# Moving the write and the read-back of a tile's turned rows in a one-core recommendation tower

## The edit

The write of the following tile's `rows` moves from step 2 of the odd block to its step 11. The read-back moves from step 8 of that odd block to step 5 of the even block behind it, which is the tile's own first block; there it is taken for all tiles but the first. Tile 1, whose rows are turned behind block 1, is still written there, and is read in step 5 of block 2 in place of step 3.

```diff
-READ_AT = 8
+READ_AT, WRITE_AT = 5, 11
...
                     if following and not turned_behind(following):
                         if step < TURNS_AT:
                             repeat_rows(following, step + 1)
-                            if step + 1 == QUARTERS - 1:
-                                write_rows(following)
                         elif step < TURNS_AT + QUARTERS:
                             store_cols(following, step - TURNS_AT, turn_ps)
-                        if step == READ_AT:
-                            read_rows(following)
-                    if block == TILE_BLOCKS and step == TURNS_AT:
-                        read_rows(1)
+                        if step == WRITE_AT:
+                            write_rows(following)
+                    if not odd and tile and step == READ_AT:
+                        read_rows(tile)
```

## The program it belongs to

```python
e = jnp.stack([tbl_0[ids[:, 0]], ..., tbl_38[ids[:, 38]]], axis=1)
for W in (W0, W1):
    z = jnp.einsum('bmd,bnd->bdmn', X0, Xi)
    z = z.reshape(z.shape[0], z.shape[1], M0 * mi)
    Xi = jnp.einsum('bdp,po->bod', z, W)
    res.append(Xi)
z = jnp.sum(jnp.concatenate(res, axis=1), axis=-1)
h = jnp.concatenate([z, dense_ctx], axis=1)
h = jnp.maximum(h @ W_top1 + b_top1, 0.0)
h = jnp.maximum(h @ W_top2 + b_top2, 0.0)
y = h @ W_top3
```

## The kernel as it stood

| what | value |
|---|---|
| median of 3 runs (lowest, highest) | 855.89 us (855.71, 855.91) |
| the profiled execution's own time | 855.84 us |
| its span | 854.0 us |
| TensorE matmul busy | 737.1 us (86%) |
| GpSimd busy, 560 gathers | 578.5 us (68%) |
| VectorE, ScalarE busy | 317.3 us, 285.2 us |
| share of the chain that ended last: GpSimd, issue, TensorE | 67%, 20%, 11% |
| last gather begins | 750.28 us |
| `turned_rows<-rows`, `x0t<-turned_rows` | 16 of 312.0 KB each, from 58.0 to 760.3 us and from 66.9 to 773.6 us |
| queue of these two | 66048 packets, 10.23 MB, 12.8% of 16 engines |

### Its profile

One profiled execution on the slowest core, in us unless ns is written; L12 is line 12 of the kernel. 1 busy time (PEld: TensorE's weight loads), 2 busy tenths in 40 slices (PEclk: granted clock), 3 DMA queues, 4 the chain that ended last, 5 costly groups with the idle time before them and its releaser, 6 DMA issues.

```text
span 854.0 us, 18007 instructions
## 1 busy us (share of the span) xinstructions
PE 737.1 (86%) x7584; PEld 698.2 (82%) x7584; DVE 317.3 (37%) x471; ACT 285.2 (33%) x411; POOL 578.5 (68%) x564
## 2 busy tenths in 40 slices
PE   0015927989999898999989998999999998999988
PEld 0015926989999898989989998999898998999977
DVE  3103504344443435353524444253525253343310
ACT  2021131424252434343342523343432433252231
POOL 6777777777777777777777777777777777720000
PEclk9999957999999999999999998999999999999998
DMA  8238166465747464747546574556475563735100
GB/s 277 39 27 187 39 91 157 47 184 50 183 54 183 65 143 100 113 125 98 150 43 178 55 178 65 119 126 113 125 105 142 70 173 27 178 55 151 57 2 1
DMA packets 113954, 91.23 MB, mean 107 GB/s; under 512 B 82221, under 2 KB 91445, under 8 KB 113730
## 3 DMA queue, kind: packets, MB, share of 16 engines
q1 hardware_dynamic: 29906, 75.23, 31.0%
q10 hardware_dynamic: 66048, 10.23, 12.8%
q0 software_dynamic: 17920, 4.62, 9.1%
HBM read 19.23 MB, written 5.12 MB: 29 GB/s over the span
## 4 chain that ended last, share of the span: by engine, by line
POOL 67%; issue 20%; PE 11%; DMA 1%; ACT 1%; POOLq 0%; ACTq 0%
POOL emb L322 67%; PE cin_ps L617 4%; PE cin_ps L653 3%; PE mom_ps L641 1%; PE mom_ps L758 0%; PE turn_bank L667 0%; PE turn_bank L676 0%; DMA emb<-in_tbl,ids_sb 0%; PE cin_ps L628 0%; DMA ids_sb<-in_ids 0%; ACT moments L388 0%; PE turn_bank L683 0%; PE turn_bank L594 0%; PE cin_ps L750 0%; POOLq L118 0%
## 5 line engine op out<-in xcount | busy, mean ns | idle before, releaser
L322 POOL DMA_INDIRECT emb<-in_tbl,ids_sb x560 | 578.3, 1033 | 174.0 <-issue 170.4
L617 PE MATMUL cin_ps<-w_sb,pairs 128*128 128x128 f32 x3072 | 408.4, 283 | 53.6 <-DVE pairs L517 34.7
L617 PEld LDWEIGHTS cin_ps<-w_sb,pairs 128*128 128x128 f32 x3072 | 379.4, 197 | 65.9 <-issue 31.8
L517 DVE TENSOR_TENSOR pairs<-cols,slots 128x512 f32<-128x512 f32 x192 | 129.7, 692 | 252.8 <-DMA slots<-cols 160.8
L517 DVE TENSOR_TENSOR pairs<-slots 128x512 f32<-128x512 f32 x192 | 130.1, 691 | 137.6 <-PE cin_ps L617 134.8
L653 PE MATMUL cin_ps<-moments,w_sb 128*128 128x128 f32 x1248 | 178.8, 282 | 0.0
L653 PEld LDWEIGHTS cin_ps<-moments,w_sb 128*128 128x128 f32 x1248 | 159.5, 197 | 3.1
L388 ACT COPY moments<-mom_ps 128x1280 f32<-128x1280 f32 x64 | 78.4, 1226 | 205.2 <-PE mom_ps L641 205.2
L594 PE MATMUL turn_bank<-ident_sb,rows 128*128 128x128 f32 x244 | 38.7, 283 | 48.5 <-ACT rows L352 46.5
L641 PE MATMUL mom_ps<-diag,x_sb 32*128 32x80 f32 x2048 | 72.8, 278 | 1.5 <-ACT moments L388 1.5
L641 PEld LDWEIGHTS mom_ps<-diag,x_sb 32*128 32x128 f32 x2048 | 63.1, 186 | 9.2 <-issue 1.6
(11 more groups left out here) (54 smaller groups left out, 234.2 us busy)
## 6 DMA issues: line engine op xcount, KB each, us to landing
slots<-cols SPq DMA_DIRECT2D x224, 156.0 KB
slots<-cols SPq DMA_DIRECT2D x64, 200.0 KB
emb<-in_tbl,ids_sb POOLq DMA_INDIRECT x560
left_in<-cols SPq DMA_DIRECT2D x64, 112.0 KB
turned_rows<-rows ACTq DMA_DIRECT2D x16, 312.0 KB
x0t<-turned_rows ACTq DMA_DIRECT2D x16, 312.0 KB
left_in<-cols SPq DMA_DIRECT2D x64, 78.0 KB
wide_ids<-in_looked_ids SPq DMA_DIRECT2D x16, 256.0 KB
```

The source lines that it names most:

```text
L322: pool.indirect_dma_start(out=emb[:, s % 2, t, f * DIM:(f + 1) * DIM], out_offset=None, in_=tables[f], in_offset=bass.IndirectOffsetOnAxis ...
L517: nc.vector.tensor_tensor(pairs[:, n % PAIR_BUFS, :], slot[x], slot[y], ALU.mult).then_inc(pairs_done, 1)
L617: last = mm(cin1_ps[half][:, j * OUT:(j + 1) * OUT], pairs[:, n % PAIR_BUFS, j * P:(j + 1) * P], w0_sb[:, group, :], start=(group == 0 and ...
```

## Measured

Change in run time: +7.7%.

The changed kernel takes 922.72 us (median of 4 runs, 919.76 to 938.51) against 855.80 us (855.34 to 855.91) of the kernel before in the same comparison. The ratio is 1.0771, with a 95% interval of 1.0727 to 1.0816: 66.9 us slower. Medians are taken over all executions of a kernel; a ratio leaves out those more than 1.5% above its fastest, here the one of 938.51 us. The profiled execution took 920.19 us, with a span of 918.3 us against 854.0.

What follows compares the result with a forecast made beforehand. Up to 755 us the gathers bound the kernel, then a nearly full TensorE for 99 us. 855.9 + 0.7 + 1.7 gave 858.3 us, or 856 to 857 with less traffic; it took 857.6, range 854.8 to 860.8.

Steps and rivals of the forecast that it cites:

- what it adds is a short fuse: Read issued in step 5, needed by ScalarE in step 8, takes 9.1 us: block 28 loses 0.7 us, block 30 1.7.
- in earlier tiles such a delay hides in the wait for the gather: In tiles before the last gather lands, a late read costs nothing, as ScalarE waits for the gathered rows anyway.
- No gain from the freed `slots` loads: Even blocks: taking 312 KB of small packets from the `slots` loads gains nothing, since TensorE never waits for VectorE behind 755 us.

## Review

### Why the prediction was wrong

It forecast 857.6 us, from 854.8 to 860.8, with slower at 0.42. The kernel takes 922.72 us.

**The main cause**, which no term of the sum held, is the write in its new place. The prediction spoke of the 312 KB only as packets that the change takes away from the loads of `slots`, and priced the write in step 11 at nothing. But step 11 of the odd block comes 0.8 us ahead of the issue of the `left_in` loads and beside the last of `slots`. One write takes 5.0 us of all 16 DMA engines in a quiet stretch of the kernel before and 3.6 us of them in the new place, where all transfers together then moved 71 GB/s from 637 to 640 us. With the write alone put back to step 2, and the read left where the change puts it, the kernel took 856.87 us against 854.8 of the kernel before: the 66.9 us are gone but for about 2. With the write late and no read at all it took 886.6 to 903.4 us (median 895.56), so the write alone costs 34 to 41 us. With the write moved to step 8, still in the burst of loads, it took 880.0 to 906.7 us.

The late write works by two ways. It makes `left_in` late: VectorE waited 141.4 us for it in place of 62.1, and TensorE 43.4 us more for VectorE. And it makes the read of `x0t` late, which stands in the chain of the changed kernel with 14%, `left_in` with 4%.

**The step "what it adds is a short fuse"**: the prediction reckoned that the read, issued three steps ahead of its use, takes 9.1 us, and loses 0.7 us in block 28 and 1.7 in block 30. With the write put back the kernel was 2.1 us slower, near the 2.4 of that sum, and this is luck (the interval of the ratio, 0.9999 to 1.0037, just reaches no change). The reads of these two blocks took 7.6 and 7.0 us; in block 28 ScalarE still waited 0.60 us for the gather behind `diag`, and behind 755 us TensorE never waited for x1. Neither loss came where it was forecast. In the changed kernel the read itself is slow: one took 16.6 us (644.92 to 661.5), and 27 to 32 us of the loss come with the read. With VectorE's product of `left_in` three steps later, TensorE's use of it two steps later and all else as in the changed kernel, TensorE's wait for VectorE was 34.9 us in place of 78.1, and its wait for x1 80.8 in place of 21.3 (in an execution of 942.1 us); the four executions took 915.3 to 942.1 us, so with `left_in` cured the late read still holds the kernel back.

**The step "in earlier tiles such a delay hides in the wait for the gather"** held for small delays alone. The slack was there to be read: TensorE lost 18.6 us in 9 waits for x1 before, 3.2 us at most in one. In the changed kernel TensorE waits 2.9 us more for VectorE and multiplies 1.3 us longer per tile (43.4 and 18.8 us over 15 tiles), which uses the slack up; after that the chain no longer goes through GpSimd, whose share fell from 67% to 12%. The wait of ScalarE for gathers fell from 12 times to 2.

**No gain from the freed `slots` loads** was right: with the read alone moved out of them, to either of two later places, VectorE waited 126.3 and 129.9 us for `slots` in place of 160.8, and the kernel took 856.87 and 856.94 us, no less than before.

**The clock** was no term of the sum. TensorE's multiplications took 18.8 us more, at a mean granted clock of 0.948 in place of 0.968; behind a pause of 4.7 us the granted clock was 0.50 and 16 multiplications took 3.78 us in place of 2.05.

What the sum should have held: VectorE could wait some 6 to 6.7 us for `left_in` without starving TensorE (an estimate: VectorE's wait less TensorE's in the same block, 10.8 less 4.7 and 8.5 less 1.8 in two of them; waits of 5.8 and 5.9 us, with the read put in the write's place, left the kernel at 856.94 us). The kernel before used 4.1 of these on the average. The late write makes it 9.4 us, 3 us too much. With half of the write left at the early place and half at the late one it is 6.1 us (92.0 / 15), which just fits, and the kernel took 858.2 us.

Not settled: why one write of 2048 packets of 156 bytes takes 5.0 us of the engines, where a read of the same takes 1.9 and a write of 1024 such packets 0.9; and by which part of the queueing the read's 16.6 us come about. That the late write is the condition of the slow read is shown; the way between them is argued from the order of the transfers.

### What to carry to other kernels

A transfer that nobody waits for still has a price: the time for which it holds the DMA engines. Look up that time in a quiet stretch of the trace, by the share of its queue, and ask which loads with a deadline stand behind its new place and what slack they have. A wait of VectorE that TensorE does not feel is slack partly used, not slack to spare; when one late arrival is cured, look whether it was hiding a second; and do not take the price of half a store for half the price of the store: here it was a fifth (0.9 us and 5.0).

### What the runs showed of the hardware

- The price of a transfer of small packets follows neither from its bytes nor from its packet size: 2048 packets of 156 bytes take 5.0 us of all 16 DMA engines as one write to memory, 1.9 us as one read from it, and 0.9 us per half when the write is made in two of 1024 packets. The whole write begins at 230 GB/s and goes on at about 40. In the same place beside the `left_in` loads the read left the kernel at 856.94 us, the write at 922.72.
- Transfers that ScalarE issues delay those of SyncE: VectorE's waits for `left_in`, which SyncE loads, rose from 62.1 to 141.4 us by a write on ScalarE's queue. The Trainium skill, "DMA: Bandwidth & Descriptors", "Issuing engines are not separate DMA queues", says that issuing from several engines saves only the time to issue; the trace agrees.
- The loss does not grow with the late bytes in proportion: half of the late write cost 2.2 us, all of it 66.9.
